# Warm-up products and a reordered preamble in a convolution, FFN and LoRA kernel

**Profiler page.** The page is one execution under the profiler, slowest core; times in us unless marked ns, Lnnn a source line. Parts: engine busy times, 40 slices in busy tenths (PEclk is TensorE's granted clock), DMA queues, the critical chain, the costliest instruction groups (busy, mean ns, idle before and its releaser), DMA issues.

```text
span 1611.2 us, 23473 instructions
## 1 busy us (share of the span) xinstructions
PE 1586.8 (98%) x8826; PEld 810.2 (50%) x8826; DVE 1188.3 (74%) x2105; ACT 379.5 (24%) x486; POOL 64.8 (4%) x82
## 2 busy tenths in 40 slices
PE   7989999999999999999999999999999999999998
PEld 5534555555555555555555555555555555555554
DVE  7887777877777877777777777777777777777761
ACT  3772221222121222121222121222221222221210
POOL 2101000000000000000000000000000000000000
PEclk9999999999999999999999999999999999999999
DMA  9530222211122211122211122211122211122110
GB/s 397 180 117 7 73 79 79 78 50 41 65 78 78 78 49 43 65 78 78 78 47 45 65 78 78 78 45 46 65 78 78 78 42 48 66 78 78 52 48 32
DMA packets 28100, 121.55 MB, mean 75 GB/s; under 512 B 3632, under 2 KB 5936, under 8 KB 22960
## 3 DMA queue, kind: packets, MB, share of 16 engines
q1 hardware_dynamic: 27504, 120.12, 20.3%
q10 hardware_dynamic: 576, 1.16, 0.2%
HBM read 87.11 MB, written 34.16 MB: 75 GB/s over the span
## 4 chain that ended last, share of the span: by engine, by line
PE 91%; issue 3%; DVE 3%; ACT 1%; DMA 0%; POOL 0%; DVEq 0%; POOLq 0%; SPq 0%; ACTq 0%
PE out_ps L994 26%; PE out_ps L1000 26%; PE out_ps L996 26%; PE conv_ps L974 10%; PE out_ps L1054 2%; DVE wst L689 1%; ACT wst L483 1%; PE conv_ps L963 1%; DVE wbound L671 1%; PE t_ps L987 0%; DMA xq<-in_xq 0%; DVE pmax L587 0%; PE t_ps L989 0%; ACT conv_ps L473 0%; ACT out_ps L473 0%
## 5 line engine op out<-in xcount | busy, mean ns | idle before, releaser
L994 PE MATMUL out_ps<-wst,yt_mem 128*128 128x512 f16 x1984 | 590.0, 379 | 5.4 <-DVE yy_mem L699 5.4
L996 PE MATMUL out_ps<-wst,yt_mem 128*128 128x512 f16 x1984 | 590.2, 379 | 0.0
L1000 PE MATMUL out_ps<-wst,yt_mem 128*128 128x512 f16 x1984 | 589.1, 378 | 0.0
L996 PEld LDWEIGHTS out_ps<-wst,yt_mem 128*128 128x128 f16 x1984 | 192.5, 97 | 236.3 <-issue 1.6
L651 DVE SCALAR_TENSOR_TENSOR yy_mem<-yy_mem,yb 128x256 f32<-128x256 f32 x240 | 105.6, 481 | 245.5 <-ACT yy_mem L420 245.5
L1000 PEld LDWEIGHTS out_ps<-wst,yt_mem 128*128 128x128 f16 x1984 | 158.5, 97 | 176.1 <-issue 0.8
L994 PEld LDWEIGHTS out_ps<-wst,yt_mem 128*128 128x128 f16 x1984 | 160.9, 97 | 159.8 <-issue 6.1
L420 ACT ACTIVATE yy_mem<-conv_ps,es 128x512 f32<-128x512 f32 x120 | 82.5, 687 | 553.8 <-PE conv_ps L974 545.6
L413 ACT ACTIVATE xsp<-yy_mem,scl 128x1024 f16<-128x1024 f32 x120 | 137.8, 1148 | 282.8 <-DVE yy_mem L631 282.8
L635 DVE SCALAR_TENSOR_TENSOR xsp<-yy_mem,scl,xsp 128x1024 f16<-128x1024 f32 x120 | 153.7, 1281 | 58.2 <-ACT xsp L413 58.2
L974 PE MATMUL conv_ps<-xsp,g_sp 128*128 128x256 f16 x1440 | 177.5, 273 | 3.7 <-DVE yy_mem L643 3.7
(11 more groups left out here) (105 smaller groups left out, 856.2 us busy)
## 6 DMA issues: line engine op xcount, KB each, us to landing
xq<-in_xq SPq DMA_DIRECT2D x32, 1026.5 KB, 6.5
wst<-in_xr SPq DMA_DIRECT2D x62, 512.0 KB, 3.9
out<-wst SPq DMA_DIRECT2D x62, 512.0 KB, 2.6
wst<-in_wt SPq DMA_DIRECT2D x8, 2048.0 KB, 32.2
bst<-b_parts_scratch SPq DMA_DIRECT2D x18, 64.0 KB, 2.8
yy_mem<-in_xr SPq DMA_DIRECT2D x2, 512.0 KB, 9.1
out<-yy_mem SPq DMA_DIRECT2D x2, 512.0 KB, 2.9
xsp<-in_g SPq DMA_DIRECT2D x1, 768.0 KB, 5.1
```

What stands on the lines that cost most here:

```text
L994: nc.tensor.matmul(out_ps[:, c, :], yh, w_part(c, k, 0), start=(k == 0), stop=False)
L996: nc.tensor.matmul(out_ps[:, c, :], yh, w_part(c, k, 1), start=False, stop=False)
L1000: nc.tensor.matmul(out_ps[:, c, :], yl, w_part(c, k, 0), start=False, stop=False)
```

**Timings so far.**

| what | us |
|---|---|
| median of 3 runs (lowest, highest) | 1616.46 (1614.65, 1617.12) |
| profiled execution: its own time, its span | 1613.67, 1611.2 |
| TensorE busy in the span | 1586.8 (98%) |
| TensorE busy between 100 and 120, and between 140 and 160 | 15.67 and 16.29 of 20 |
| last product of image 0 on TensorE ends | 98.96 |
| granted TensorE clock from 104 to 108, from 108 to 112 | 0.57, 1.00 |
| granted TensorE clock from 144 to 148, from 152 to 156 | 0.63, 1.00 |
| VectorE in image 1's dense step: LoRA stack (L751 to L771), combine (L629 to L631), one adapter's mask (L713), low part (L635), finish and transpose (L651 to L643) | 1.6, 1.3, 2.3, 1.3, 2.4 |
| GpSimd all-reduce of image 3's maximum starts, and the next GpSimd work | 132.58, 140.12 |

**Reference program.**

```python
conv = conv1d(x, weight, groups=4, taps=9, pad=4) + (c @ c_weight.T)[:, :, None] + bias
y    = conv @ ffn_weight.T + ffn_bias            # 2048 x 2048 weight
lo   = (conv @ A[adapter].T) @ B[adapter].T      # rank 16, one of 3 adapters, or none
out  = x + y + lo
```

**Modification.** TensorE begins with 48 products of a zeroed bf16 tile by itself (128x128), as soon as GpSimd has zeroed it, ahead of its wait for the first input. VectorE adds up the first two chunks of image 0 ahead of the last eighth-pieces of the weight instead of among them. The second half of image 0's residual lies in `bsel` instead of `yy_mem`, so the first combine of image 2 need not wait for its store and moves up, with its ScalarE half ahead of the scaling of `bst`. Image 3's maximum is spread over the partitions by a TensorE product (after step 22 of image 1's 32) and a VectorE reduction instead of a GpSimd all-reduce. Three spreads of weight maxima move one or two steps later.

```diff
+WARM_UP = 48
-        X_PMAX = 4
+        X_PMAX = 3
+        SPREAD_X3 = 6
+        X3_AT = 22
...
-                return yy_mem[:, h * UNIT:(h + 1) * UNIT]
+                return yy_mem[:, 0:UNIT] if h == 0 else bsel[:].bitcast(F32)
...
-            spread_x_max(1, 1)
             for g in range(GROUPS):
                 low_y(2, 0, g)
...
+            high_x(2, 0, 0)
             for j in range(CHUNKS):
                 scale_bst(j)
-            high_x(2, 0, 0)
...
-                if isinstance(n, int) and n == 1:
+                if isinstance(n, int) and n in (1, 3):
                     link(last)
...
                         dve.wait_ge(bst_scaled, CHUNKS)
+                        dve.wait_ge(s_store[1], 16)
...
                     if (j, i) == (3, 0):
                         x_max(2, 0)
-                        for c in range(2):
-                            chunk_out(0, 0, c)
+                    if (j, i) == (3, 2):
+                        x_scales(2, 0, X_PMAX + 1)
+                        dve.wait_ge(yl_ready, GROUPS)
+                        combine_x(2, 0, 0)
                 if j + 1 < CHUNKS:
                     w_scale(j + 1)
+                if j == 2:
+                    for c in range(2):
+                        chunk_out(0, 0, c)
             for c in range(2, CHUNKS):
                 chunk_out(0, 0, c)
-            x_scales(2, 0, X_PMAX)
-            dve.wait_ge(s_store[1], 16)
-            combine_x(2, 0, 0)
             low_x(2, 0, 0)
...
                     if first:
                         x_max(n + 2, par)
+                        spread(xcol(par))
+                    conv_out(n + 1, nxt, 0)
+                    if first:
+                        gather_max(xcol(par), SPREAD_X3)
                         stack_t(n, par)
-                    conv_out(n + 1, nxt, 0)
                     combine_x(n + 1, nxt, 2)
...
-                    x_scales(n + 2, par, n + X_PMAX)
+                    x_scales(n + 2, par, X_PMAX + 1)
...
+            pe.wait_ge(pool_init, 1)
+            for i in range(WARM_UP):
+                nc.tensor.matmul(conv_ps[:, 1, 0:P], t_stack[:], t_stack[:], start=True, stop=True)
             pe.wait_ge(s_pack, 16)
...
+                    if first and i == X3_AT:
+                        spread_max(SPREAD_X3)
                     if i == t_at:
                         transpose_t(n)
...
-            dense_first(1, {8: SPREAD_W[1]})
+            dense_first(1, {10: SPREAD_W[1]})
...
-            dense_first(2, {13: SPREAD_W[2]}, t_at=2)
-            dense_first(3, {14: SPREAD_W[3]}, lora_at=6)
+            dense_first(2, {15: SPREAD_W[2]}, t_at=2)
+            dense_first(3, {15: SPREAD_W[3]}, lora_at=6)
```

**Predicted.** The prediction took TensorE, 98% busy, to bound the kernel. About 8.3 us won by the middle of image 1, mostly given back at the second wait, left 4.1 us net: 1612.3 us, range 1608.0 to 1615.3.

**Outcome.** Run time stayed within half a per cent, down by 0.25%.

The changed kernel takes 1611.1 us (median of 7 runs, 1610.1 to 1612.34) beside 1615.41 us for the kernel before (7 runs); the ratio is 0.9975, with a 95% interval of 0.9965 to 0.9985. The profiled execution took 1611.1 us, its span is 1609.3 us.

The account below looks back on a forecast made before the run.

Parts of the forecast that it names:

- First wait: Before image 1: TensorE starts near 98.4 us instead of 104.33 and avoids the 0.57 clock, worth 1.5 us.
- Second wait: Before image 2's third group: VectorE waits for image 3's spread; group at 140.5 against 144.64, TensorE idle nearly 7 us.
- Start: First convolution: warm products bring full speed, but its third group needs ScalarE's first copy; 0.9 us gained, not 1.6.
- The sum: From image 2's third group on the order is unchanged, so the net gain is about 4.1 us.
- The way to a slower time: 48 products unoverlapped at the low clock delay the first convolution by over 4 us: about 1618 us; chance of slower 0.04.

**Why the prediction came out as it did.**

The time was forecast at 1612.3 us with a range of 1608.0 to 1615.3, and 1611.1 was measured. The main mechanism held; the term for the warm-up failed.

The main cause of the outcome is that the change removes TensorE's wait at the start of image 1, and GpSimd's all-reduce, but puts a new wait in their place. VectorE stands 7.38 us for a TensorE product that spreads image 3's maximum and that TensorE issues only after step 22 of 32. The work VectorE still has behind it decides when the third convolution group of image 2 can run. With that product issued after step 17 and nothing else altered, the kernel took 1606.02 us instead of 1611.1, and TensorE's 6.71 us of idle time there were gone, though 2.58 us then stood ahead of the fourth group. The new spread without the early additions and the move of the residual by itself were not run, so their own shares are not shown.

- First wait. Forecast: TensorE starts image 1 5.9 us sooner (not counting the start of the kernel) and keeps the full clock, worth 1.5 us more. Measured: 5.55 us sooner, 98.78 for 104.33, and 7.1 us sooner at the middle of the step. It held, with help that the forecast did not count: TensorE had been busy with image 0 until 98.96, later than the 98.4 forecast for image 1. In the change image 0's dense step is 1.3 us shorter (75.28 us for 76.56): a wait of 1.52 us at 59.60, ahead of one of the weight spreads that moved, is gone from it. With VectorE's early additions as the only change to the kernel before, image 1 also starts early, at 98.30, but its third group comes only 0.5 us sooner: alone the move is worth little in the traces, though the median fell by 2.3 us, from 1615.87 to 1613.58.
- Second wait. Forecast: 20.1 us from the middle of image 1 to the third group, nearly 7 us of them idle, and a fall to the low clock. Measured: 141.66 - 121.60 = 20.1 us, 6.71 us idle, and a granted clock of 0.50 from 140 to 144. The 10.8 us forecast from the middle to the end of the spread are not the sum of the two terms named for them, 6.47 for five steps and 1.3 for a group: seven steps, the group and a spread of 0.4 us give them, and 10.77 were measured. The step held, and with it the sum of VectorE's chain behind the spread: 9.3 us forecast, 9.3 measured from the end of the spread (132.37) to the third group (141.66). The Trainium skill, in "PSUM — Partial Sum Buffer", section "Engine vs sequencer instructions", calls the queues of ScalarE, VectorE and GpSimd strict FIFO. The trace agrees: the combine that stands behind the reduction and the LoRA stack on VectorE's list needs nothing from the spread and still ran only at 134.38.
- Start. Forecast: the warm-up shortens the start by 0.9 us. This is the step that failed. Measured: the first convolution took 12.21 us for 12.26, and image 0's dense step began 0.3 us later, as x landed 0.4 us later in that execution. Without the 48 products the kernel took 1610.72 us, with them 1611.1, which is no difference that the runs can tell. The forecast left out that TensorE stands idle between the eight small products of the context and the convolution, 0.60 us in the kernel before. The faster clock also shortened the context products, from 1.92 to 1.08 us, and so lengthened this gap to 1.39 us, and after it the clock was low. With 24 more products in that gap the clock stayed at 1.00 and the dense step began 1.1 us sooner, at 21.61, with the convolution's third group waiting for ScalarE's copy as forecast. So the price was about right, by one trace, and its condition was missing.
- The sum. Forecast 4.1 us; the traces show 2.98 us at the third group, and the missing 1.1 us are the warm-up's 0.9 and the 0.3 of the later start. TensorE's last product keeps them (1603.33 for 1606.30); behind it 0.4 us are lost, so that the two profiled executions differ by 2.6 us (1613.67 and 1611.1). The medians differ by 4.3 us (1615.41 and 1611.1), and no trace shows where the rest lies. The agreement of 4.1 with 4.3 is thus partly chance.
- The way to a slower time, products that run unoverlapped past the landing of x, did not happen: 48 products took 4.86 us and ended at 6.02, before the first input. The price put on it does not add up either: a delay of 4 us gives 1616.3, and 1618 needs 5.7.

**What to carry to other kernels.**

When a wait is removed, follow each other engine's list in program order to the next place where the fast engine meets it; what the first wait cost is kept only if that place moves too. A cross-engine round trip (a maximum out to TensorE and back) should be issued as soon as its input is there, not at a fixed later step: here the input was ready at 122.7 us and the product went out at 131.98, and five steps sooner were worth 5.1 us between the medians. A warm-up has to run on until the work it is meant for arrives; measure the gap with the warm clock, since the work in between shrinks too.

**What the runs showed of the hardware beyond what was expected.**

TensorE's granted clock fell after a short and broken idle stretch: in the changed kernel 0.51 us idle, 1.08 us of context products and 1.39 us idle were followed by 0.57 in the next 4 us. The same start, with the program unchanged up to there, in the kernel that issues image 3's spread after step 17 (0.67, 1.08 and 1.39 us) gave 0.50 up to 13 us, as its windows view of TensorE shows:

```profile
9.00:11.00 2.00, 2.00 (x5) 0.50 1.05 446
11.00:13.00 2.00, 2.00 (x6) 0.50 1.04 441
```

There the first convolution took 13.67 us, 1.4 us more than the 12.26 us of the kernel before, which has no warm-up. So in that execution a warm-up that ended too soon cost about as much as the filled one gained. Other idle stretches, of 0.78 us at 98 us and of 1.52 us at 22.7 us in the changed kernel, were followed by full speed; 2.82 us in the kernel before and 2.58 us in the kernel with the spread after step 17 were followed by 0.63 and 0.60 from 144 to 148. The Trainium skill, in "TensorE: Matmul & The Clock Gate", Part 1, section "What's actually happening", has two levels, 1.2 and 2.4 GHz, of which the lower is the default and activity releases the higher, and adds that the number of slow products at a start differs from run to run. The traces agree: the 48 warm-up products took 4.59, 4.86 and 5.30 us in three traces, about 0.10 us each, and the 24 that filled the gap took 1.50 us, 0.06 each.

Two short VectorE instructions took longer while GpSimd worked. In the kernel with the spread after step 17 a cast of 16 columns (L760, at 127.23) took 1.10 us instead of 0.18, with GpSimd at work from 127.15 to 128.31. In the changed kernel a combining step of image 2 (L633, at 142.34) took 1.38 us instead of 0.42, with GpSimd at work from 142.26 to 143.44. The overlap is all that the traces show of the cause.

The granted clock of a first stretch has to be read with care: in the kernel before the windows view gives 1.00 for it, but its first convolution ran 5 recorded products in the first 2 us and 11 in each 2 us from 12.62 on. It gives 1.00 for the whole warm-up of the changed kernel as well. There the count of products tells the clock, not the column.
